# Third feed-forward: gate and value products signalled apart, ten key blocks beside it; fourth attention: the last two key blocks moved behind the second scores, sums of squares in column groups

**Profiler page.** The page is one execution under the profiler, slowest core; times in us unless marked ns, Lnnn a source line. Parts: engine busy times, 40 slices in busy tenths (PEclk is TensorE's granted clock), DMA queues, the critical chain, the costliest instruction groups (busy, mean ns, idle before and its releaser), DMA issues.

```text
span 558.3 us, 8644 instructions; the slowest of 8 cores (550.8 to 558.3 us)
## 1 busy us (share of the span) xinstructions
PE 456.6 (82%) x3187; PEld 304.2 (54%) x3187; DVE 368.6 (66%) x733; ACT 277.8 (50%) x572; POOL 222.4 (40%) x256
## 2 busy tenths in 40 slices
PE   2999789997669994688887857687998598968996
PEld 1454768875458553134444344243587466658885
DVE  3566487668675975888888834778332663127996
ACT  2555326534423541788889845446443562114441
POOL 2302255622302000387777740868653000034772
PEclk9999799999757886555557565899898989988999
DMA  7991000008500005699999992900643100000000
GB/s 173 338 314 26 1 1 1 1 1 283 192 1 1 0 1 190 194 174 174 171 169 178 162 150 90 335 28 1 201 156 94 77 2 0 0 2 1 1 1 19
DMA packets 74641, 54.48 MB, mean 98 GB/s; under 512 B 69133, under 2 KB 70453, under 8 KB 72680
## 3 DMA queue, kind: packets, MB, share of 16 engines
q1 hardware_dynamic: 74600, 53.94, 38.5%
HBM read 36.89 MB, written 0.26 MB: 67 GB/s over the span
## 4 chain that ended last, share of the span: by engine, by line
PE 48%; DVE 19%; POOL 16%; issue 9%; ACT 3%; DMA 3%; SPq 1%; POOLq 0%; DVEq 0%; ACTq 0%
POOL arena_b L1469 12%; PE ps L376 6%; PE ps L1092 3%; PE ps L1103 3%; PE ps L1366 3%; DVE arena_c_r L561 3%; PE ps L2147 3%; PE ps L2189 3%; PE ps L2177 3%; PE ps L2199 2%; PE ps L1934 2%; PE ps L1289 2%; DMA ctxT<-in_ctxT 2%; PE ps L657 2%; PE ps L339 1%
## 5 line engine op out<-in xcount | busy, mean ns | idle before, releaser
L451 POOL TENSOR_TENSOR arena_c_r<-arena_a,arena_c_r 128x512 fp32r<-128x512 f32 x33 | 43.0, 1304 | 123.7 <-ACT arena_c_r L441 123.1
L1522 DVE TENSOR_SCALAR_CACHE_REDUCE arena_a<-ps,arena_c 128x1024 bf16<-128x1024 f32 x64 | 84.0, 1312 | 7.5 <-PE ps L1619 1.2
L1579 ACT ACTIVATE arena_a<-ps,arena_c 128x1024 f32<-128x1024 f32 x64 | 76.5, 1195 | 4.9 <-DVE arena_a L1522 4.7
L1619 PE MATMUL ps<-arena_c 128*128 128x512 bf16 x128 | 62.1, 587 | 17.1 <-ACT arena_a L1579 12.9
L376 PE MATMUL ps<-arena_c_r 128*128 128x256 f32 x306 | 43.7, 299 | 0.9 <-DVE arena_c_r L561 0.9
L376 PEld LDWEIGHTS ps<-arena_c_r 128*128 128x128 f32 x306 | 39.9, 201 | 3.1 <-DVE arena_c_r L561 1.1
L1631 PEld LDWEIGHTS ps<-arena_c,arena_b 128*128 128x128 f16 x512 | 31.1, 105 | 13.6 <-issue 10.6
L1469 POOL TENSOR_SCALAR arena_b<-arena_a,arena_c 128x1024 f16<-128x1024 f32 x32 | 35.8, 1118 | 3.1
L1631 PE MATMUL ps<-arena_c,arena_b 128*128 128x16 f16 x512 | 31.8, 175 | 6.2 <-DMA arena_b<-arena_b 4.7
L1934 PE MATMUL ps<-arena_b,ctxT 128*128 128x512 f32 x64 | 34.7, 672 | 1.5 <-DVE x_res L1537 1.5
L1469 POOL TENSOR_SCALAR arena_b<-arena_a 128x1024 f16<-128x1024 f32 x32 | 33.4, 1045 | 2.5
(11 more groups left out here) (328 smaller groups left out, 1045.0 us busy)
## 6 DMA issues: line engine op xcount, KB each, us to landing
arena_a<-in_m_wa SPq DMA_DIRECT2D x1, 2176.0 KB, 10.6
arena_a<-in_m_wb SPq DMA_DIRECT2D x1, 2176.0 KB, 16.6
arena_b<-in_m_w SPq DMA_DIRECT2D x1, 2176.0 KB, 9.5
ctxT<-in_ctxT SPq DMA_DIRECT2D x2, 1024.0 KB, 11.9
arena_a<-in_m_wa SPq DMA_DIRECT2D x1, 2048.0 KB, 12.1
arena_a<-in_m_wb SPq DMA_DIRECT2D x1, 2048.0 KB, 18.4
arena_a<-in_m_w SPq DMA_DIRECT2D x1, 2048.0 KB, 24.1
arena_a<-in_ctx SPq DMA_DIRECT2D x1, 2048.0 KB, 9.9
```

The lines of the kernel that those rows point to most:

```text
L451: nc.gpsimd.tensor_tensor(w_l[:, b % DEEP], wab[:, :, :, b * P:(b + 1) * P], w_h[:, b % DEEP], ALU.subtract).then_inc(rests, 1)
L1522: nc.vector.tensor_scalar(scaled, score(i, half), nsq[:, j, h:h + 1], start, ALU.mult, ALU.min, accum_out=bias[:, i % 2, half:half + 1]).t ...
L1579: nc.scalar.activation(part(n, half, ex), score(n, half), ACT.Exp, scale=sq[:, j, h:h + 1], bias=bias[:, n % 2, half:half + 1], accum_out= ...
L1619: m = nc.tensor.matmul(score(n, half)[:, b * BANK:(b + 1) * BANK], a2_qT[:, h, j * P:(j + 1) * P], a2_kT[:, h // 2, (2 * half + b) * BANK: ...
```

**Timings so far.**

| what | value |
| --- | --- |
| time, median of 3 runs | 558.73 us |
| the profiled execution: span of its slowest core | 558.3 us |
| spans of the 8 cores in it | 550.8 to 558.3 us |
| median of each die: span, granted TensorE clock | 555.6 us, 0.841; 554.1 us, 0.840 |
| TensorE (PE) busy | 456.6 us (82%) |
| VectorE (DVE) busy | 368.6 us (66%) |
| ScalarE (ACT) busy | 277.8 us (50%) |
| GpSimd (POOL) busy | 222.4 us (40%) |

**Computes.**

```python
def bit_linear(x, w, b):                       # third feed-forward
    gamma_x = clip(max(abs(x), -1), 1e-05)     # x rounded to 8 bits per row
    x_dq = clip(round(x * 127 / gamma_x), -128, 127) * gamma_x / 127
    gamma_w = clip(mean(abs(w)), 1e-05)        # w rounded to -1, 0, 1
    w_dq = clip(round(w / gamma_w), -1, 1) * gamma_w
    return x_dq @ w_dq.T + b
gate = silu(bit_linear(x, gate_w, gate_b))     # 256 -> 1024
val = bit_linear(x, val_w, val_b)              # 256 -> 1024
x = x + bit_linear(gate * val, out_w, out_b)   # 1024 -> 256
...
q = rms_norm((x @ Wq).reshape(B, S, 16, 128), q_norm_w)    # fourth attention
k = rms_norm((ctx @ Wk).reshape(B, S_enc, 4, 128), k_norm_w)
v = (ctx @ Wv).reshape(B, S_enc, 4, 128)
probs = softmax(q @ k.T / sqrt(128))           # 4 heads share one key head
x = x + (probs @ v) @ Wo
```

**Patch.** Third feed-forward: the gate half and the value half of the up-projection are two products with a signal each, and VectorE evaluates them in two steps. TensorE runs four key products first, then the turn (the transposes) of key block 0, the turn of the quantised input, the first gate product, the turn of block 1, the first value product and the second gate product. The other engines' slots are rearranged, and ten blocks instead of eleven stand beside this layer.

Fourth attention: blocks 10 to 13 are made before the queries; blocks 14 and 15 are made in the loop over the scores, in buffers of their own, their products behind the scores of step 1, their turns in steps 3 and 4. The sums of squares of a group are 8 matmuls of 128 columns, with a weight of 32 columns that is one in column a, each on a quarter of the rows of PSUM; the rows are copied, turned by one transpose and copied again. Matmuls, row copy, transpose and second copy of a group signal one another, and the last group is summed behind the scores of step 0.

```diff
                def gate_value(t):
-                    eng.wait_ge(gv, t + 1)
+                def gate(t):
+                    eng.wait_ge(gv, 2 * t + 1)
                     after(eng, sm, t)
                     nc.vector.scalar_tensor_tensor(a, ps[:, GB:GB + 2, :].rearrange("p a b -> p (a b)"), x_dq[:, 0, t:t + 1], bias_g,
                                                    op0=ALU.mult, op1=ALU.add).then_inc(am, 1)
...
+                def value(t):
+                    eng.wait_ge(gv, 2 * t + 2)
...
-                at = {0: [(sizes,), (ternary, 0, 0), (ternary, 0, 1)], 1: [(ternary, 0, 2), (ternary, 1, 0)], 2: [(ternary, 1, 1), (ternary, 1, 2)],
-                      3: [(gate_value, 0)], 4: [(hidden, 0)], 5: [(ternary, 2, 0), (quantised, 0)], 6: [(ternary, 2, 1)],
-                      7: [(ternary, 2, 2), (gate_value, 1)], 8: [(hidden, 1)], 9: [(quantised, 1)], 10: [(result, 0), (result, 1)]}
+                at = {0: [(sizes,), (ternary, 0, 0), (ternary, 0, 1), (ternary, 0, 2)],
+                      1: [(ternary, 1, 0), (ternary, 1, 1), (ternary, 1, 2), (gate, 0)], 2: [(value, 0)], 3: [(hidden, 0)],
+                      4: [(quantised, 0), (gate, 1)], 5: [(value, 1)], 6: [(ternary, 2, 0), (hidden, 1)], 7: [(ternary, 2, 1)],
+                      8: [(quantised, 1)], 9: [(ternary, 2, 2), (result, 0), (result, 1)]}
                 for b in range(KEYS3_BETWEEN):
                     keys3_vector(vs, b)
                     for step, *where in at.get(b, []):
                         step(*where)
-                    if b == 10:
-                        eng.sem_inc(x_done, 1)
+                eng.sem_inc(x_done, 1)
...
-                at = {2: [(turned, 0)], 3: [(silu, 0)], 6: [(hidden_turned, 0)], 7: [(silu, 1)], 10: [(hidden_turned, 1)]}
+                at = {2: [(turned, 0)], 3: [(silu, 0)], 5: [(hidden_turned, 0), (silu, 1)], 9: [(hidden_turned, 1)]}
...
+                def up(t, bank, w):
+                    for n in range(2):
+                        for kb in range(KB):
+                            m = nc.tensor.matmul(ps[:, bank + n, :], xqT[:, kb, t * P:(t + 1) * P], w[:, kb, n * BANK:(n + 1) * BANK],
+                                                 start=kb == 0, stop=kb == KB - 1)
+                    m.then_inc(gv, 1)
+
+                def gate(t):
                     eng.wait_ge(xq_cp, 1)
+                    eng.wait_ge(tern_made, 1)
+                    after(eng, am, t)
+                    up(t, GB, t_g)
+
+                def value(t):
                     eng.wait_ge(tern_made, 2)
                     after(eng, vm_, t)
-                    for bank, w in ((GB, t_g), (VB, t_v)):
-                        for n in range(2):
-                            for kb in range(KB):
-                                m = nc.tensor.matmul(ps[:, bank + n, :], xqT[:, kb, t * P:(t + 1) * P], w[:, kb, n * BANK:(n + 1) * BANK],
-                                                     start=kb == 0, stop=kb == KB - 1)
-                    m.then_inc(gv, 1)
+                    up(t, VB, t_v)
 
                 def hidden_turned(t):
...
-                at = {0: [(sizes, 0)], 2: [(turned, 0)], 3: [(gate_value, 0)], 4: [(gate_value, 1)], 6: [(hidden_turned, 0)],
-                      8: [(result, 0)], 10: [(hidden_turned, 1), (result, 1)]}
+                behind = {0: [(sizes, 0)], 5: [(hidden_turned, 0)], 9: [(hidden_turned, 1), (result, 0), (result, 1)]}
                 for b in range(KEYS3_BETWEEN):
-                    keys3_tensor(b)
-                    for step, t in at.get(b, []):
+                    keys3_product(b)
+                    if b == 3:
+                        keys3_turn(0)
+                        turned(0)
+                        gate(0)
+                        keys3_turn(1)
+                        value(0)
+                        gate(1)
+                    elif b >= 4:
+                        keys3_turn(b - 2)
+                    if b == 4:
+                        value(1)
+                    for step, t in behind.get(b, []):
                         step(t)
...
+        LATE3 = CTILES - 2
+        late3 = ctxT[:, 1, 0:3 * G3 * P].rearrange("p (n g e) -> p n g e", n=3, g=G3)
...
+        def key_square(b):
+            return k_sq[:, b % 2] if b < LATE3 else late3[:, 0]
+
+        def key_natural(b):
+            return k_nat[:, b % NAT3] if b < LATE3 else late3[:, 1 + b - LATE3]
+
+        def key_bank(b):
+            return b % 2 if b < LATE3 else 6 + b % 2
+
+        def key_turned_bank(b):
+            return KT3B if b < LATE3 else 6 + b % 2
         w3_ok
...
-        KEYS3_BETWEEN, LN3_AFTER, FIRST_QUERIES = 11, 13, 14
-        KEY_AFTER_QUERY = {0: 14, 2: 15}
-        LAST_TURNS = {4: 14, 6: 15}
+        KEYS3_BETWEEN, LN3_AFTER = 10, 12
+        LAST_TURNS = {1: 12, 3: 13}
...
+            hot, ss_rows = take([2, P // 4]), take([P])
...
+                def rows_copied(g):
+                    eng.wait_ge(qs, 2 * g + 1)
+                    nc.vector.tensor_copy(ss_rows, ps[:, SS, 0:P]).then_inc(qsc, 1)
+
                 def sums_copied(g):
-                    eng.wait_ge(qs, g + 1)
-                    nc.vector.tensor_copy(q_ss[:, g, :], ps[:, SS, g * GROUPS:(g + 1) * GROUPS]).then_inc(qsc, 1)
+                    eng.wait_ge(qs, 2 * g + 2)
+                    nc.vector.tensor_copy(q_ss[:, g, :].rearrange("p (a j) -> p a j", a=2),
+                                          ps[:, SS, P:2 * P].rearrange("p (j r) -> p r j", j=4)[:, 0:2, :]).then_inc(qsc, 1)
...
+                            rows_copied(G - 1)
+                            sums_copied(G - 1)
                             eng.wait_ge(qr, G)
...
+                    if i in (1, 2):
+                        keys3_vector(vs, LATE3 + i - 1)
...
+                eng.wait_ge(qr, G)
+                for b in range(LATE3, CTILES):
+                    keys3_gpsimd(gs, b)
...
+                    if i < 2:
+                        keys3_scalar(ss, LATE3 + i)
+                    if i in (3, 4):
+                        keys3_copy(ss, LATE3 + i - 3)
...
                     eng.wait_ge(qsq, 2 * (g + 1))
-                    after(eng, qsc, g)
-                    for i in range(GROUPS):
-                        m = nc.tensor.matmul(ps[:, SS, g * GROUPS + i:g * GROUPS + i + 1], q_sq[:, g, 2 * i:2 * i + 2, :, :].rearrange("p b h s -> p (b h s)"),
-                                             ones[:, 0:1], start=True, stop=True)
+                    eng.wait_ge(qsc, 2 * g + 1)
+                    for a in range(2):
+                        for j in range(4):
+                            u = 4 * a + j
+                            m = nc.tensor.matmul(ps[j * P // 4:(j + 1) * P // 4, SS, 0:P], hot[:, a, :],
+                                                 q_sq[:, g, 2 * u:2 * u + 2, :, :].rearrange("p b h s -> p (b h s)"), start=a == 0, stop=a == 1)
                     m.then_inc(qs, 1)
+
+                def sums_turned(g):
+                    eng.wait_ge(qsc, 2 * g + 2)
+                    nc.tensor.transpose(ps[:, SS, P:2 * P], ss_rows, ident[:]).then_inc(qs, 1)
 
                 for n in range(QP):
...
-                sums_of_squares(G - 1)
-                eng.wait_ge(k3_cp, CTILES)
+                eng.wait_ge(k3_cp, LATE3)
...
+                    if i == GROUPS - 1:
+                        eng.wait_ge(k3_cp, CTILES)
                     if i < GROUPS:
                         scores(i)
+                    if i == 0:
+                        sums_of_squares(G - 1)
+                    if i == 1:
+                        sums_turned(G - 1)
+                        keys3_product(LATE3)
+                        eng.wait_ge(qsc, 2 * G + 1)
+                        keys3_product(LATE3 + 1)
                     if 2 <= i < GROUPS + 2:
                         turn(i - 2)
+                    if i in (3, 4):
+                        keys3_turn(LATE3 + i - 3)
```

More of the change, by code:

```diff
@@ L1761, in sizes @@
                     eng.wait_ge(f2_sizes, 2)
-                def gate_value(t):
-                    eng.wait_ge(gv, t + 1)
+                def gate(t):
+                    eng.wait_ge(gv, 2 * t + 1)
                     after(eng, sm, t)
@@ L1922, in keys3_turn, with keys3_product @@
             for g in range(G3):
-                m = nc.tensor.transpose(ps[:, KT3B, g * P:(g + 1) * P], k_nat[:, b % NAT3, g, :], ident[:])
+                m = nc.tensor.transpose(ps[:, key_turned_bank(b), g * P:(g + 1) * P], key_natural(b)[:, g, :], ident[:])
             m.then_inc(k3_tn, 1)
-        def keys3_tensor(b):
+        def keys3_product(b):
             pe = nc.tensor
@@ L1931, in keys3_tensor @@
                 pe.wait_ge(*a3_in)
-            after(pe, k3_read, b - 1)
+            if b < LATE3:
+                after(pe, k3_read, b - 1)
             for kb in range(KB):
-                m = nc.tensor.matmul(ps[:, b % 2, :], ctxT[:, kb, b * P:(b + 1) * P], a3_wk[:, kb, :], start=kb == 0, stop=kb == KB - 1)
```

(65 more changed lines are left out.)

**Outcome.** New time over old: 0.987, so faster.

The changed kernel takes 551.99 us (median of 4 runs, 551.09 to 552.09), the kernel before 559.01 us (median of 4, 557.08 to 561.09): a ratio of 0.987 with a 95% interval of 0.9833 to 0.9907, 7.0 us less. The gain is clear of noise and, at 1.3%, under 2%. The spans of the cores went from 550.8 to 558.3 us in the profile of before to 544.2 to 550.1 us. In the runs of the experiments further down, some cores of nearly every execution, of the kernel before too, were granted a lower mean clock (0.78 to 0.82) and took mostly 10 to 25 us longer; only the other cores are compared, and only over stretches.

A forecast was written before the change was run, and what follows sets the result against it. It took GpSimd's scaling of key block 1 to hold the feed-forward and TensorE to bound the attention until the first scores. 5 + 6.7 - 2.9 = 8.8 us, plus some 0.9 us, gave 549 us, range 544 to 555 us.

The forecast's parts named there:

- 6.7 us up to the first scores: Attention before the first scores: cheaper and moved sums plus two key products leaving, minus one block coming in, 6.7 us less.
- 0.9 from starts between products: Attention queries: some 0.9 us more gained from starts between query products.
- get back 2.9: Behind the first scores: about 2 us for the last group's sums and 0.9 us for two late turns come back.
- Three groups of sums: Attention queries: column-group matmuls and a transpose at 0.6 us a group, three groups saving about 3.6 us.
- The two late blocks: Before the first scores: two key products of four matmuls leave, saving 3.4 us at 1.72 us for four.
- The block that came in: Attention before the first scores: one block formerly beside the feed-forward comes in and costs 2.2 us.
- their turns alone: Score loop: the two late turns fall where TensorE is the limit again, costing 0.9 us.
- Moving the fourth group of sums behind the first scores: Takes 1.92 us out before the first scores; adds about 2 us between them and the first exponential.
- the earlier gate: Third feed-forward: gate product ahead of key block 1's turn may start near 356 us, not 360.99, gaining 3 us.
- the block that leaves: Third feed-forward: one key block fewer beside the layer gains 2 us.
- The way to a slower kernel: TensorE stalls on GpSimd in the feed-forward and late keys in first score steps: 562 us, slower at 0.04.

**Why the forecast held for the attention in sum and was too large for the feed-forward.**

The forecast was 549 us, between 544 and 555; measured were 551.99 us against 559.01, 7.0 us less where 9.7 had been forecast. It gave 0.90 to "faster" and 0.06 to "the same". The gain is clear of noise, but by a threshold of 2% the forecast gain (1.7%) and the measured one (1.3%) would both be "the same".

**The main cause of the measured gain is that TensorE, the limit between the feed-forward and the first scores, has less to do there.** Call "queries" the stretch from the end of the feed-forward's last output product to the end of the last query copy: it fell from 33.61 to 29.20 us. With the one-column sums of squares put back alone, it grew from 29.20 to 32.03 us; with key blocks 14 and 15 put back between the queries alone, it grew to 33.19 us. These are 2.83 + 3.99 = 6.8 us. One block that was beside the feed-forward came in and took 2.49 us (29.20 us against 26.71 with the feed-forward part undone), which leaves 4.3 us; the two traces differ by 4.41.

Point by point:

- *The attention was forecast to give 6.7 us up to the first scores and 0.9 from starts between products, and to get back 2.9.* That is 4.7 net. Measured were -4.41 in the queries, -0.83 from there to the first exponential and +0.35 in the scores, 4.9 net. The sum came out right because errors in its terms cancelled. Three groups of sums were to save 3.6 us and saved 2.83. The two late blocks were to save 3.4 and saved 3.99, because their turns leave the queries too (0.44 us each), which the forecast left out on that side. The block that came in cost 2.49 and not 2.2, close to the 2.48 us from one block to the next on GpSimd. In the score loop the two late blocks cost 0.35 us as a whole, where 0.9 had been forecast for their turns alone. Of the 0.9 us from starts between products no run shows anything: what the other terms leave over in the queries is 0.1 us.
- *Moving the fourth group of sums behind the first scores was forecast to save 1.92 us in front of them and to cost about 2 us behind them.* The cost was 3.4 us: from the end of the first scores to the first exponential it was 1.04 us on the slowest core before and is 4.44 us now. What paid for it was more than the sums. Before, TensorE waited 0.81 us for VectorE's squares of the last query in front of the sums; now the first scores start at once and the wait lies beside them. And the first scores took 1.81 us before, with the clock at its lower level for most of them, and take 1.09 now. So 0.77 + 1.92 + 0.72 = 3.4 us were saved in front of 3.4 us behind, and the whole stretch, 5.58 us on this core before, is 5.58 us on every core now. The other cores gained up to 1.1 us, since their sums too ran at the lower clock before. That the net was near zero was luck in part: the wait and the clock are in no term of the forecast. The chain of that core before, from the last query copy (its sums and scores, 427.24 to 430.96 us, are left out); the last line is the first exponential:

```profile
425.82 0.61 ACT arena_c L2093
426.42 0.81 issue
...
432.00 1.88 ACT arena_c L2110 x8
```

- *The feed-forward was forecast to give 5 us, "3 us from the earlier gate and 2 us from the block that leaves". This is the step that failed.* The layer became 1.5 us shorter in the median: 0.9 on the four cores that had 45.8 us before, 2.5 on the four that had 47.4, where TensorE's clock was at its lower level for the first gate and value products. The block that it sent away cost 2.49 us in the attention, so the part as a whole brought nothing: with it undone alone the stretches from the start of the layer to the end of the attention took 141.06 us against 142.63 on cores that have 45.8 us in the layer, and by an estimate the same as now on the others.
- *The way to a slower kernel was forecast as TensorE held by GpSimd in the feed-forward and by the late keys in the scores, 562 us.* The first half happened, at 1.5 us (next paragraph); the second cost no more than 0.35 us.

The feed-forward's step failed in three places. The first gate product did start where it was forecast, 10.0 us after the layer's start, and its evaluation on VectorE came 3.3 to 5.0 us earlier (13.6 us after the start on all cores, before 16.9 us on four and 18.5 to 18.6 on four). But the first *value* product still stood behind the turn of key block 1 on TensorE, which waited for GpSimd, and VectorE stood idle for 1.96 to 2.16 us before it; with that product put ahead of the turn the layer took 43.4 us, 1.5 less. Second, the new slots put the output product of tile 0 at the very end, behind the last ternary pass, and there is one buffer for the turned hidden values, so tile 1's copy waited for it: product 1.88, copy 1.03, product 1.89 us in a row. A second buffer alone took 1.36 us off on two cores, and on two others 3.0 us off the layer with 0.8 us given back in the queries. With both mended the layer took 40.4 to 42.1 us, 2.8 to 4.5 less, and the queries 0.2 to 0.8 more; over both stretches that is 3.2 us in the median, and with the 1.5 us above 4.7, around the 5 us forecast. Third, a key block beside this layer costs VectorE, the engine that sets the pace, one sum of 0.7 us, not the 2 us that I had read from TensorE's share. That last point is argued from the rows and wasn't run by itself, and the first two already cover what was missing.

**What to carry to other kernels.**

When an operation is split so that its first half can start early, follow the second half as well: here it stayed behind the very wait that the split was to avoid. Background work (key blocks beside a layer) costs each stretch what the engine that paces that stretch spends on it: 2.5 us for a block ahead of the queries, where GpSimd takes 2.48 us for each, and by an estimate 0.7 us of VectorE beside the feed-forward. So moving a block between stretches is not neutral. And when the last steps of a layer are regrouped, look at single buffers between them; a wait for a buffer's reader hides until the reader is moved to the end.

**What the runs showed of the hardware.**

GpSimd's small operations stretch while VectorE works through the ternary passes from SBUF to SBUF. On core 1 of the changed kernel (timeline):

```profile
350.63 1.23 DVE L1742 TENSOR_SCALAR arena_a<-arena_a 128x2048 f32<-128x2048 f32 x1
350.71 2.04 POOL L2005 TENSOR_TENSOR arena_c<-arena_c 128x512 f32<-128x512 f32 x1
351.89 1.95 DVE L1744 TENSOR_SCALAR arena_a<-arena_a 128x2048 bf16<-128x2048 f32 x1
...
355.89 2.42 POOL L151 TENSOR_TENSOR arena_c<-var_e,neg_half 128x4 f32<-128x4 f32 x1
...
358.39 1.04 POOL L2005 TENSOR_TENSOR arena_c<-arena_c 128x512 f32<-128x512 f32 x1
...
360.68 1.01 POOL L151 TENSOR_TENSOR arena_c<-var_e,neg_half 128x4 f32<-128x4 f32 x1
...
382.00 2.36 POOL L151 TENSOR_TENSOR arena_c<-var_e,neg_half 128x4 f32<-128x4 f32 x1
```

A root of four elements took 2.42 us beside the passes (3.09 in the kernel before) and 1.01 us away from them; a scaling 2.04 and 1.04 us; and the pass L1744 itself 1.95 us beside the scaling and 1.23 us later. Transfers are not the reason: the root at 382.00 us took 2.36 us beside VectorE's passes with no DMA at all (busy share 0.00). The Trainium skill says on the page "GPSIMD Engine Reference", section Key points, that GpSimd shares its SBUF interfaces with VectorE and contends with those of its instructions that run in a two-port mode or have two inputs in SBUF. The trace agrees on the contention; it doesn't show in which mode these one-input passes ran. The 1.4 us that it added to this root are part of why key block 1 was late for the value product.

TensorE's clock fell in the kernel before between the queries and the first exponential, and not in the changed one. There TensorE waited 1.46 us for the last query copy and VectorE's squares, and then ran the last group's 16 one-column sums. On core 0 the clock had fallen when the sums ran: they took 2.81 us, and the first scores 1.93. On core 3 it fell behind them: 1.92 and 1.81. In the kernel before, the scores of steps 0 and 1 took 3.6 to 3.7 us together on every core; in the changed kernel each of the two took 1.09 us on every core. The windows of before, two of core 0 and then one of core 3:

```profile
427.00:429.00 2.00, 2.00 (x16) 1.99 (x17) 0.17 (x1) 0.00 (x0) 0.35 (x2) 0.50 1.19 435
429.00:431.00 2.00, 2.00 (x22) 2.00 (x20) 0.80 (x2) 0.00 (x0) 1.48 (x1) 0.50 0.98 409
...
429.00:431.00 2.00, 2.00 (x22) 1.99 (x23) 0.17 (x2) 0.00 (x0) 1.34 (x2) 0.56 1.34 435
```

The granted clock is 0.50 there on core 0, the lower level of 1.2 GHz, and 0.56 on core 3, most of the window at that level. In the changed kernel the clock was 1.00 from 415 to 425 us on core 1, and the stretch from the last query copy to the first exponential is 5.58 us in it and in every kernel made from it, also with one-column sums behind the scores (5.60). On core 3 before, where the sums ran at the full clock, it was 5.58 us too. So the 0.8 us by which the stretch became shorter in the median go with the fall of the clock ahead of the sums; what in the change kept it from falling was not isolated.
